# Decoder layer on eight cores: score rows loaded in 4 KB runs, squares on ScalarE, chunk 1's features at the end of the prologue

**Profile.** The page is one execution under the profiler, slowest core; times in us unless marked ns, Lnnn a source line. Parts: engine busy times, 40 slices in busy tenths (PEclk is TensorE's granted clock), DMA queues, the critical chain, the costliest instruction groups (busy, mean ns, idle before and its releaser), DMA issues.

```text
span 390.9 us, 6460 instructions; the slowest of 8 cores (388.0 to 390.9 us)
## 1 busy us (share of the span) xinstructions
PE 355.7 (91%) x2353; PEld 303.3 (78%) x2353; DVE 227.7 (58%) x493; ACT 202.6 (52%) x451; POOL 100.2 (26%) x141
## 2 busy tenths in 40 slices
PE   6987588869889879988999999999999999999995
PEld 4476366757676657877999889989899898988985
DVE  5488845366596693687466544564644626464423
ACT  4315556256575355314834436765666656566442
POOL 8742822025264344753721000000000000000000
PEclk9998986878999999998999999999999999999999
DMA  6368998974495411221210001543140423300001
GB/s 138 77 156 179 185 141 172 126 155 104 103 181 144 120 57 54 79 85 54 56 54 3 2 0 55 151 120 107 53 151 15 137 80 107 109 1 2 1 2 54
DMA packets 48210, 34.86 MB, mean 89 GB/s; under 512 B 7721, under 2 KB 45873, under 8 KB 48178
## 3 DMA queue, kind: packets, MB, share of 16 engines
q1 hardware_dynamic: 47344, 33.39, 36.8%
q10 hardware_dynamic: 834, 1.05, 1.0%
HBM read 27.61 MB, written 6.82 MB: 88 GB/s over the span
## 4 chain that ended last, share of the span: by engine, by line
PE 70%; DVE 12%; ACT 5%; SPq 3%; POOL 3%; issue 3%; DMA 3%; POOLq 0%; DVEq 0%
PE bankA L1774 10%; PE bankB L1794 7%; PE bankB L1774 6%; PE bankC L1794 6%; PE bankC L1774 6%; PE bankE L1794 4%; PE bankD L1794 4%; PE bankC L1575 3%; PE bankB L1498 2%; SPq L533 2%; ACT E L829 2%; PE bankD L1685 2%; PE bankB L1476 2%; PE bankE L1540 2%; PE bankD L1586 1%
## 5 line engine op out<-in xcount | busy, mean ns | idle before, releaser
L1448 DVE TENSOR_TENSOR hidr<-kf,hidr 128x512 fp32r<-128x512 f32 x64 | 44.8, 700 | 86.9 <-ACT kf L1004 86.8
L756 POOL TENSOR_TENSOR E<-E,GP 128x512 f32<-128x512 f32 (+1 forms) x32 | 37.3, 1170 | 61.8 <-DVE GP L1160 61.5
L1774 PE MATMUL bankA<-qkhl,split 128*128 128x512 f32 (+1 forms) x192 | 44.0, 367 | 0.0
L1002 ACT ACTIVATE hidr<-bankA,b1p 128x512 fp32r<-128x512 f32 (+1 forms) x32 | 20.3, 635 | 37.3 <-PE bankA L1774 37.3
L1774 PEld LDWEIGHTS bankA<-qkhl,split 128*128 128x128 f32 x192 | 31.3, 189 | 4.9 <-issue 0.3
L1794 PEld LDWEIGHTS bankB<-split,hidr 128*128 128x128 f32 x240 | 32.0, 189 | 3.4 <-DVE hidr L1448 1.4
L1794 PE MATMUL bankB<-split,hidr 128*128 128x256 f32 x240 | 33.9, 282 | 0.7 <-DVE hidr L1448 0.7
L1794 PE MATMUL bankC<-split,hidr 128*128 128x256 f32 x240 | 33.9, 282 | 0.0
L974 ACT ACTIVATE GP<-bankC 128x512 f32<-128x512 f32 (+1 forms) x32 | 17.5, 546 | 26.8 <-PE bankC L1575 26.5
L1794 PEld LDWEIGHTS bankC<-split,hidr 128*128 128x128 f32 x240 | 31.0, 191 | 0.1
L1774 PE MATMUL bankB<-qkhl,split 128*128 128x256 f32 (+1 forms) x144 | 29.2, 346 | 1.1 <-DVE qkhl L1290 1.1
(11 more groups left out here) (320 smaller groups left out, 746.3 us busy)
## 6 DMA issues: line engine op xcount, KB each, us to landing
wraw<-in_w SPq DMA_DIRECT2D x16, 512.0 KB, 3.8
split<-f_dram SPq DMA_DIRECT2D x48, 96.0 KB
f_dram<-split SPq DMA_DIRECT2D x16, 256.0 KB, 4.3
qk_tm<-in_w SPq DMA_DIRECT2D x8, 512.0 KB, 3.7
wqkv_sb<-in_w SPq DMA_DIRECT2D x8, 512.0 KB, 4.3
split<-qk_dram SPq DMA_DIRECT2D x48, 64.0 KB, 3.6
qk_dram<-qkhl SPq DMA_DIRECT2D x2, 512.0 KB, 4.8
qk_dram<-qkhl_late SPq DMA_DIRECT2D x2, 512.0 KB, 6.6
```

What stands on the lines that cost most here:

```text
L756: nc.gpsimd.tensor_tensor(e, e, GW[:, u % 2, :, 0:slots(c), :], ALU.add).then_inc(p_ready, 1)
L1002: nc.scalar.activation(hidr[:, n % RING, 0, i * w:(i + 1) * w], bank("up", n)[:, i * w:(i + 1) * w], ACT.Relu, bias=b1p[:, e, k:k + 1])
L1448: nc.vector.tensor_tensor(hidr[:, n % RING, 1, :], hid[:, n % RING, :], hidr[:, n % RING, 0, :].bitcast(F32), ALU.subtract).then_inc(hid_s ...
L1774: ins = nc.tensor.matmul(dst[:, o:o + chunks * P], w1p[e % 2][w][:, c, k * P:(k + 1) * P], x3[s][:, c, tokens], start=m == 0, stop=m == le ...
```

**Timings so far.**

- median of 3 runs: 393.76 us (393.16 to 394.88)
- profiled execution, its own time: 392.64 us
- its span, slowest of 8 cores: 390.9 us (388.0 to 390.9)
- TensorE matmul busy: 355.7 us, 91% of the span
- VectorE / ScalarE / GpSimd busy: 227.7 / 202.6 / 100.2 us
- feature loads (x48, 96 KB by the page) and score loads (x48, 64 KB): SyncE queue
- packets, of them under 2 KB: 48210, 45873

**Reference program.**

```python
q, k, v = heads((layernorm(x) @ Wqkv.T + b))        # 16 heads of 16
f(x)    = exp(x_h @ proj.T - |x_h|^2/2 - max) + 1e-4  # 24 random features, x_h = x * SCALE**0.5
local   = softmax(q k^T * SCALE + window mask)       # keys i-128..i
glob    = where(f(q) f(k)^T * SCALE + mask > 0, ..., 0)
out     = (local part - glob * g) @ v + (f(q) cumsum(f(k) v)) * g
x = x + out @ Wo.T + bo
x = x + mlstm(layernorm(x), ctx)     # 4 heads
x = x + experts(layernorm(x))        # 8 experts, 256 -> 1024 -> 256
```

**Patch.** Heads are put in another order inside a row of 128 (d before head, feature before head), by a permutation of the rows of Wqkv and by views; a run of eight heads by 128 tokens is then contiguous in DRAM. A stack's two unequal parts come with one load and the third with another. Feature stacks keep their padding (32 rows per part, 96 in all). The squares move from GpSimd to ScalarE, scaled, and key maxima are taken ahead of the subtraction. Chunk 1's features are turned at the end of the prologue. The wait for a score load moves behind the start of its group, and `FILLERS` changes. The loads of `ctx_in` move behind chunk 1's.

```diff
-FROWS = 3 * M
+FROWS = 3 * MP
@@ prologue_groups (and out of attention_groups, features_of_step)
     g.append((("u", 0), "A0"))
+    g.extend([(("qfT", 1), "D"), (("kfT", 1), "E")])
@@
-FILLERS = {("x1T", 0): 5, ("sg", 0, 0): 10, ("sg", 1, 0): 20, ("sg", 2, 0): 6, ...
+FILLERS = {("x1T", 0): 5, ("s", 1, 0): 8, ("sg", 0, 0): 10, ("s", 2, 0): 8, ("sg", 1, 0): 6, ("sg", 2, 0): 6, ...
@@
-    qk_dram = nc.dram_tensor("qk_dram", [NT, 2, 4, P, P], F32, kind="Internal").ap()
-    f_dram = nc.dram_tensor("f_dram", [NT, 2, NHALF, 2, NG // 2, P, P], F32, kind="Internal").ap()
+    qk_dram = nc.dram_tensor("qk_dram", [NT, 4, 2, P, P], F32, kind="Internal").ap()
+    f_dram = nc.dram_tensor("f_dram", [NT, 2, NHALF, 2, P, NG // 2, P], F32, kind="Internal").ap()
@@ load_dots
-                for j, dst, srcs in ((0, qs[:, hs, :], (0, 1, 0)), (2, ks[:, hs, c % 2, :], (0, 0, 1))):
-                    for r, s in enumerate(srcs):
-                        sp.dma_start(dst[DH * r:DH * r + DH, :, :].bitcast(F32),
-                                     qk_dram[c, s, j + half, :, :].rearrange("(h d) n -> d h n", d=DH))\
-                          .then_inc(qs_loaded[half], 16)
+                for dst, j, pair, single in ((qs[:, hs, :], half, 0, 2), (ks[:, c % 2, hs, :], 2 + half, 1, 0)):
+                    both, high = dst[DH * pair:DH * (pair + 2), :, :], dst[DH * single:DH * (single + 1), :, :]
+                    sp.dma_start(both.bitcast(F32), qk_dram[c, j, :, :, :].rearrange("s (d h) n -> (s d) (h n)", d=DH))\
+                      .then_inc(qs_loaded[half], 16)
+                    sp.dma_start(high.bitcast(F32), qk_dram[c, j, 0, :, :].rearrange("(d h) n -> d (h n)", d=DH))\
+                      .then_inc(qs_loaded[half], 16)
@@ load_features
-                for w, dst, srcs in ((0, qfs[:, hs, :], (0, 1, 0)), (1, kfs[:, hs, c % 2, :], (0, 0, 1))):
-                    for r, s in enumerate(srcs):
-                        sp.dma_start(dst[M * r:M * r + M, :, :].bitcast(F32),
-                                     f_dram[c, w, half, s, :, :, :].rearrange("g (h m) n -> m (g h) n", m=MP)[0:M, :, :])\
-                          .then_inc(fs_loaded[half], 16)
+                for w, dst, pair, single in ((0, qfs[:, hs, :], 0, 2), (1, kfs[:, c % 2, hs, :], 1, 0)):
+                    both, high = dst[MP * pair:MP * (pair + 2), :, :], dst[MP * single:MP * (single + 1), :, :]
+                    src = f_dram[c, w, half, :, :, :, :].rearrange("s (m h) g n -> (s m) (h g n)", m=MP)
+                    sp.dma_start(both.bitcast(F32), src).then_inc(fs_loaded[half], 16)
+                    sp.dma_start(high.bitcast(F32), src[0:MP, :]).then_inc(fs_loaded[half], 16)
@@ ScalarE, in place of GpSimd's squares
+            def squares(t):
+                wait_evac(act, "qk", t)
+                if t >= 2:
+                    act.wait_ge(sq_read, t - 1)
+                nc.scalar.activation(sqt[:, t % 2, :].rearrange("p (j h d) -> p j h d", j=4, d=DH),
+                                     qk_tm[:, t % 2, :].rearrange("p (j d h) -> p j h d", j=4, d=DH), ACT.Square,
+                                     scale=(0.5 * SCALE) ** 0.5).then_inc(sq_ready, 1)
@@ VectorE, key_logits
-                nc.vector.scalar_tensor_tensor(kf[:, t, :, 0:M], sq[:, t, H:2 * H].unsqueeze(2).to_broadcast([P, H, M]),
-                                               -0.5 * SCALE, xk, ALU.mult, ALU.add).then_inc(evac_of("xdk", t), 1)
-                wait_evac(dve, "xdk", t)
-                link(nc.vector.tensor_reduce(mk[:, t, :], kf[:, t, :, 0:M], AX.X, ALU.max))
+                link(nc.vector.tensor_reduce(per_head(mk[:, t, :]), xk.rearrange("p g m h -> p g h m"), AX.X, ALU.max))
+                nc.vector.tensor_tensor(kf[:, t, :, 0:M, :], xk, over_m(sq[:, t, H:2 * H]), ALU.subtract).then_inc(evac_of("xdk", t), 1)
+                link(nc.vector.tensor_tensor(mk[:, t, :], mk[:, t, :], sq[:, t, H:2 * H], ALU.subtract))
@@ TensorE
             def scores(c, u):
+                dst = begin("s", c, u)
                 if u % (H // 4) == 0:
-                    pe.wait_ge(qs_loaded[u // (H // 4)], 96 * (c + 1))
-                dst = begin("s", c, u)
+                    pe.wait_ge(qs_loaded[u // (H // 4)], 64 * (c + 1))
@@ TensorE, end of the prologue (and out of chunk 0's step AHEAD)
             sum_features(0, [0])
+            turn_features(1, 0)
+            turn_features(1, 1)
```

More of the change, by code:

```diff
@@ L172, in attention_groups @@
                 g.append((("cxT", CTX_STEPS.index(s)), "E"))
-            if c == 0 and s == AHEAD:
-                g.extend([(("qfT", 1), "D"), (("kfT", 1), "E")])
             if s >= HP:
@@ L190, in features_of_step @@
 def features_of_step(c, s):
-    if c == 0 and s in (AHEAD, AHEAD + 1):
-        return [(1, s - AHEAD)]
     return [(c + 2, s - HP)] if s >= HP and s < HP + 2 and c + 2 < NT else []
@@ L300, in decoder_kernel @@
         bo_bc = sb("bo_bc", [P, D])
-        pdh = sb("pdh", [P, HP, MP], F32R)
-        pdl = sb("pdl", [P, HP, MP], F32R)
+        pdh = sb("pdh", [P, NG // 2, MP, HG], F32R)
+        pdl = sb("pdl", [P, NG // 2, MP, HG], F32R)
         win = sb("win", [P, 3, P])
@@ L309, in decoder_kernel @@
         ones = sb("ones", [P, HL])
-        blk = sb("blk", [P, HG * DH])
+        hsel = sb("hsel", [P, HG])
         gk = sb("gk", [P, 2 * KC, 36])
@@ L342, in decoder_kernel @@
         sq = sb("sq", [P, NT, 2 * H])
-        qkhl = sb("qkhl", [P, 2, 2, 4, P], F32R)
+        qkhl = sb("qkhl", [P, 2, 4, 2, P], F32R)
         wraw = sb("wraw", [P, 2, PCOLS])
-        qf = wraw[:, :, :].rearrange("p i (t h m) -> p (i t) h m", t=NT // 2, h=H)
-        kf = sb("kf", [P, NT, H, MP])
+        qf = wraw[:, :, :].rearrange("p i (t g m h) -> p (i t) g m h", t=NT // 2, g=NG, m=MP)
+        kf = sb("kf", [P, NT, NG, MP, HG])
         mq = sb("mq", [P, NT, H])
@@ L366, in decoder_kernel @@
         rs = sb("rs", [P, 2, H])
-        ut = sb("ut", [P, H, M])
+        ut = sb("ut", [P, NG, M, HG])
         kvs = sb("kvs", [P, NG, HG * DH])
@@ L382, in decoder_kernel @@
         with ExitStack() as prologue:
-            qkhl_late = prologue.enter_context(nc.sbuf_tensor("qkhl_late", [P, 2, 2, 4, P], F32R))
+            qkhl_late = prologue.enter_context(nc.sbuf_tensor("qkhl_late", [P, 2, 4, 2, P], F32R))
         with ExitStack() as early:
@@ L394, in decoder_kernel @@
         GW, PT = GP[:, 0, :, :, :, :], GP[:, 1, :, :, :, :]
-        ks, kfs = (split0[0:n, i, :, :].rearrange("p w (h s n) -> p (w h) s n", h=HP, s=2)
+        ks, kfs = (split0[0:n, i, :, :].rearrange("p w x -> p (w x)").rearrange("p (s h n) -> p s h n", s=2, h=H)
                    for i, n in ((0, QROWS), (1, FROWS)))
@@ L412, in decoder_kernel @@
         ct_slots = [sqt[:, 0, :], sqt[:, 1, :], qf32[2].rearrange("p g n -> p (g n)"), OT.rearrange("p g n -> p (g n)")]
-        x3 = [qkhl[:, i, :, :, :].rearrange("p s j n -> p (s j n)").rearrange("p (k n) -> p k n", k=KC) for i in range(2)]
+        x3 = [qkhl[:, i, :, :, :].rearrange("p j s n -> p (j s n)").rearrange("p (k n) -> p k n", k=KC) for i in range(2)]
         x3h, x3l = x3
@@ L417, in decoder_kernel, with real, by_head, over_m @@
                wqkv_sb[:, :, :].rearrange("p k n -> p (k n)")[:, 0:PCOLS], wraw[:, 0, :], wraw[:, 1, :]]
-        hid = kf[:, :, :, :].rearrange("p t h m -> p t (h m)")
+        hid = kf[:, :, :, :, :].rearrange("p t g m h -> p t (g m h)")
         def slots(c):
             return 1 if c == 0 else 2
+        def real(f, t):
+            return f[:, t, :, 0:M, :].rearrange("p g m h -> p g (m h)")
+        def by_head(flat):
+            return flat.rearrange("p (g m h) -> p g m h", m=MP, h=HG)[:, :, 0:M, :]
+        def over_m(v):
+            return v.rearrange("p (g h) -> p g h", h=HG).unsqueeze(2).to_broadcast([P, NG, M, HG])
+        def per_head(v):
+            return v.rearrange("p (g h) -> p g h", h=HG)
+        def feature_slot(h):
+            return h // HP * HP + h % HG * 2 + h % HP // HG
         def at(name):
@@ L540, in store_features @@
                     for w in range(2):
-                        sp.dma_start(f_dram[c, w, half, :, :, :, :].rearrange("s g p n -> p (s g) n"),
-                                     fhl[:, w, half, :, :, :].rearrange("p s g n -> p (s g) n").bitcast(F32))                          .then_inc(f_stored[half], 16)
+                        sp.dma_start(f_dram[c, w, half, :, :, :, :].rearrange("s p g n -> p s (g n)"),
+                                     fhl[:, w, half, :, :, :].rearrange("p s g n -> p s (g n)").bitcast(F32))\
+                          .then_inc(f_stored[half], 16)
             def load_features(c, half):
@@ L560, in _ @@
             for h in range(HP):
-                sp.dma_start(pd[DH * h:DH * h + DH, h, 0:M], proj).then_inc(proj_loaded, 16)
+                sp.dma_start(pd[h:P:HP, h, 0:M], proj).then_inc(proj_loaded, 16)
             for (kern, c0) in ((igk, 0), (fgk, 32)):
@@ L572, in _ @@
                 wait_evac(sp, "qkT", t)
```

(87 more changed lines are left out.)

14 lines of the change are left out of this document (5 added, 9 removed).

**After the run.** The edit saved 0.62% of the run time.

The changed kernel takes 391.24 us (median of 14 runs, 388.96 to 397.51) where the kernel before takes 393.65 us in the same runs: a ratio of 0.9938 with a 95% interval of 0.9915 to 0.9962, a gain of 2.4 us. The forecast was 386.5 us, a gain of 7.2.

The account below looks back on a forecast made before the run. The prediction took TensorE to be held in the first attention chunks by loads SyncE issues one after another. Waits 4.1 + constant products 1.6 + clock 1.5 = 7.2 us gave 386.5 us, range 381 to 391.5.

Parts of the forecast that it names:

- starts earlier by what attention wins: Expert stage, over half of the span: untouched by the change, it starts earlier by attention's gain; no separate size given.
- The second half of chunk 1's scores: First attention chunks: these scores land before TensorE asks, removing 2.44 us of idle time.
- the SyncE queue's issue time holds the loads: First attention chunks: SyncE issues loads one after another, about 0.5 to 0.6 us each; 2 of 6 issues per half go.
- A higher clock in the steps after 60 us: Steps after the prologue's end: TensorE runs at a higher clock, estimated to win 1 to 2 us.
- Chunk 2's first scores and the constant products: Chunk 2's first scores land before TensorE asks, 1.66 us; twenty constant products become 8 + 6, 1.6 us less.
- The price of 0.26 us: TensorE's constant products in front of waits: each was counted at 0.26 us.
- Nothing was to be won at the prologue's end: Prologue's end: eight new products (2.1 us) and transposes replace 2.18 us idle; feature scores still start at about 52 to 53 us.
- The squares on ScalarE and the strided reads: Prologue: squares on ScalarE and strided reads on VectorE cost about 0.5 us, which earlier first score loads give back.
- The strongest case for a slower kernel: Feature loads of 96 rows gain no rate, products delay TensorE by 14 x 0.26 + 2.1 us: 396.5 us; slower, chance 0.05.

**Why the prediction missed the size.**

The direction was right, and the time lies inside the range, but only just: 391.24 us against 386.5 with 381 to 391.5, and a gain of 2.4 us where 7.2 were summed.

**The main cause: what was won early was given back on the slowest cores, where TensorE's clock fell to half once more.** The step that failed is the last one of the prediction: that the expert stage, which comes behind attention and the mLSTM, "starts earlier by what attention wins". The sum stopped at the first chunks and put nothing for what the clock does behind them. By the end of chunk 0 the cores had won 5.4 us in the mean (80.35 to 74.98), and core 5, the slowest in both kernels, 5.0. Afterwards cores 3 and 4 ran at 0.50 for 10.2 us from about 102 us on and lost 3.35 us in chunk 2 (24.85 instead of 21.5); cores 2 and 5 ran at 0.50 for 6.8 us from 137 and 143 us on and lost 2.9 us in chunk 3 (29.1 instead of 26.2). Core 5 lost another 1.2 us in chunk 2, where it waited 0.97 us for features, so that it gave back 4.0 of its 5.0 us between the ends of chunks 0 and 3 (72.56 us before, 76.58 after). The time is that of the slowest core, and in the profiled executions of the changed kernel and of three variants of it the slowest core was each time one whose clock fell behind chunk 0; over the runs the middle core gained 4.2 us (388.0 to 383.75), the slowest 3.0.

The evidence is a run that only put constant products, four at a time, into waits of 0.8 to 1.1 us from chunk 0's end on: no core fell below 1.00 between 97 and 152 us, every core took 71.9 to 72.8 us from chunk 0's end to chunk 3's, and the time fell from 391.24 to 386.33 us. Part of these 4.9 us isn't shown to come from the products, as chunk 0 ended 1.6 us earlier in the mean of that run's cores, and they could act on its last 2.5 us alone. The same products in the kernel before brought it to 391.06 us, so that the change is worth 4.7 us where the clock is held, and 2.4 where it isn't. So the clock from chunk 0's end on explains about half of the 4.8 us that were missing, 4.7 - 2.4 = 2.3; the rest was missing at chunk 0's end already and belongs to the terms below.

The clock follows what TensorE did before, but not that alone. In the changed kernel core 3 stood idle for 0.85 and 0.81 us between 99.9 and 102.8 us, and the lower level began at 102.7. Core 0 had the same two gaps between 98.0 and 100.9 us and kept 1.00:

```profile
100.77 0.63 PE L1551 MATMUL bankE<-ident,kf 128*128 128x128 f32 x4 [0.85 <-DVE split L1140]
...
102.78 1.09 PE L1616 MATMUL bankD<-ident,OTq 128*128 128x128 f32 x4 [0.81 <-ACT OTq L1005]
```

```profile
98.86 0.63 PE L1551 MATMUL bankE<-ident,kf 128*128 128x128 f32 x4 [0.84 <-DVE split L1140]
...
100.87 0.63 PE L1616 MATMUL bankD<-ident,OTq 128*128 128x128 f32 x4 [0.81 <-ACT OTq L1005]
```

The Trainium skill's page "TensorE: Matmul & The Clock Gate" (Part 1) says that "the default state is throttled, and activity releases the throttle", and that the monitor runs freely, without starting anew with the kernel. The traces agree with both: four cores of the changed kernel, which had waited 1.7 to 2.4 us for loads, had the lower clock for 10.2 us from 55 to 58 us on, the other four, which had waited 1.3 us at most, had none there; and cores 0 and 3 came out of like gaps in different ways. What decides which core is hit in a given execution stays open.

**The second half of chunk 1's scores was to land before TensorE asks, a gain of 2.44 us.** On the slowest core the wait is 2.34 us; in the mean of eight it fell from 2.2 to 1.1. The step behind it, that the SyncE queue's issue time holds the loads, took too little into account: with two of six loads gone the queue's stretch from the first feature store to the last feature load shrank by 1.9 us only (12.0 to 10.1), as it must wait for the stores to land (0.9 us), and the DMA engines are no less full than before (a share of 1.02 to 1.06 from 40 to 53 us after 0.89 to 0.98). Loading a quarter fewer feature rows with half more issues left the waits as they were (1.7 us per core after 1.5), so that neither bytes alone nor issues alone are shown to be the limit.

**A higher clock in the steps after 60 us was to give 1 to 2 us.** It went the other way on the slowest core: behind the wait that stayed, the clock was at 0.50 for 10.2 us (57.7 to 67.9), against 6.8 us from 59.4 before, and the steps from that wait to the last turn of probabilities ahead of chunk 2's first scores took 69.76 - 57.88 = 11.9 us instead of 70.21 - 60.17 = 10.0. By chunk 0's end the cores have come apart: the four with this low clock end it at 75.4 to 77.1 us, the others at 73.1 to 74.0.

**Chunk 2's first scores and the constant products were to give 1.66 + 1.6 us.** They gave more: from the last turn of probabilities ahead of chunk 2's first scores to chunk 1's first feature scores, 7.74 us (70.21 to 77.95) became 3.18 (69.76 to 72.94), a gain of 4.6. The wait of 1.66 us is gone, and the fourteen products take 1.63 + 1.21 us, 0.20 us each, where the twenty had taken 5.23, 0.26 each. The price of 0.26 us was a mixture: from 73.0 to 76.4 us the twenty ran at the lower level. The gain here is thus partly the clock's.

**Nothing was to be won at the prologue's end.** Some was: the feature scores of chunk 0 start at 51.39 instead of 52.36 us, 1.0 earlier, and from there to chunk 1's late scores another 1.3 us went (6.49 after 7.81 us), in steps that no longer turn chunk 1's features, for which the sum had no term. The squares on ScalarE and the strided reads cost at most the 0.2 us by which chunk 0's sums of features begin later (45.26 after 45.06), less than the 0.5 allowed for. On core 5 these pieces add up to the 5.0 us at chunk 0's end: 1.0 + 1.3 - 1.8 + 4.6. That they come as near to the summed 7.2 is in part luck: of the terms one gave nothing, one went the other way, and others gave more than forecast.

**The strongest case for a slower kernel, 396.5 us, was that loads of 96 rows instead of 72 move no faster and that the products in front of waits delay TensorE.** No sum gives that time: its products alone, 14 x 0.26 + 2.1, would be 5.7 us. The 96-row loads did not make the kernel slower. The layout and the loads without the second half of the change (chunk 1's features at the prologue's end, the new constant products) did: 395.93 us, with the same kind of fall, in the profiled execution one core at half clock for 10.2 us behind a 2.02 us wait.

**What to carry to other kernels.**

Where the time is that of the slowest of several cores, a gain read from one core's trace has to survive the clock on all of them: look at the granted clock core by core and at where the idle gaps will lie after the change, and count a gain that ends in a stretch of short waits as open. Constant products inside such waits cost 0.8 us per core here, in the last attention chunk; with them the changed kernel took 386.33 us after 391.24, and the kernel before 391.06 after 393.88. Before pricing loads by their issue time, look at the share of the DMA engines beside it.

**What was not expected of the hardware.**

The same two idle gaps of TensorE, 0.8 us each, leave one core at full clock and send another to half for 10.2 us. On the cores that were hit, these 10.2 us at half clock cost chunk 2 a third of their length (24.85 us instead of 21.5), and 6.8 us at half clock cost chunk 3 2.9 us (29.1 instead of 26.2).

From 40 to 53 us, over all cores, the kernel before, with rows of 512 B in its loads and stores, moved 157 to 178 GB/s at a DMA share of 0.89 to 0.98, and the changed kernel, with runs of 4 KB in the loads and 1 KB in the feature stores, 202 to 237 GB/s at 1.02 to 1.06: the engines move more in the same busy time. The Trainium skill's page "DMA: Bandwidth & Descriptors" (Specifications) puts the smallest transfer for line rate at 512 B or more; in this mixture of loads and stores 512 B was not enough for the rate that longer runs reached, and the measurement decides. No run changed the length of the rows alone.
